# The last expert's second product in two passes: seven token tiles chunk by chunk, then the eighth alone from weight halves kept on chip

**Profiler page.** One profiled execution on the slowest core, in us unless ns is written; L12 is line 12 of the kernel. 1 busy time (PEld: TensorE's weight loads), 2 busy tenths in 40 slices (PEclk: granted clock), 3 DMA queues, 4 the chain that ended last, 5 costly groups with the idle time before them and its releaser, 6 DMA issues.

```text
span 1523.8 us, 18932 instructions
## 1 busy us (share of the span) xinstructions
PE 1467.0 (96%) x6759; PEld 1199.9 (79%) x6759; DVE 1005.5 (66%) x1687; ACT 729.8 (48%) x986; POOL 190.4 (12%) x161
## 2 busy tenths in 40 slices
PE   8994699999999999999999999999999999999995
PEld 6773577888888888888888888888888888888884
DVE  5666677678746785668657774678567864776432
ACT  5773444365435544454445443554445444544322
POOL 0000300211011301102020301130110202030003
PEclk9997799999999999999999999999999999999998
DMA  6874656494116431525143511543152515251104
GB/s 218 240 194 111 166 179 229 124 187 118 56 55 139 92 85 51 145 65 118 42 131 77 132 56 59 135 101 87 49 146 61 112 42 141 67 125 56 42 28 56
DMA packets 166252, 164.40 MB, mean 108 GB/s; under 512 B 109584, under 2 KB 109712, under 8 KB 165136
## 3 DMA queue, kind: packets, MB, share of 16 engines
q1 hardware_dynamic: 151632, 121.24, 28.8%
q0 software_dynamic: 14528, 41.95, 12.7%
HBM read 112.82 MB, written 33.55 MB: 96 GB/s over the span
## 4 chain that ended last, share of the span: by engine, by line
PE 95%; DVE 2%; DMA 1%; POOL 1%; issue 1%; ACT 0%; POOLq 0%; SPq 0%; DVEq 0%; ACTq 0%
PE BBt L1664 20%; PE Pt L1664 20%; PE BBt L1604 18%; PE Pt L1604 17%; PE BBt L1593 5%; PE Pt L1548 5%; PE BBt L1401 5%; PE Pt L1432 1%; PE BBt L1413 1%; PE Pt L1444 1%; DMA XB<-in_xT 0%; POOL out L544 0%; DVE XF L989 0%; DVE OH L1110 0%; PE BBt L1577 0%
## 5 line engine op out<-in xcount | busy, mean ns | idle before, releaser
L1664 PE MATMUL Pt<-RG 128*128 128x512 f32 x1344 | 324.2, 389 | 0.0
L1664 PE MATMUL BBt<-RG 128*128 128x512 f32 x1344 | 323.5, 390 | 0.0
L1664 PEld LDWEIGHTS BBt<-RG 128*128 128x128 f32 x1344 | 251.7, 188 | 54.7 <-issue 2.7
L1664 PEld LDWEIGHTS Pt<-RG 128*128 128x128 f32 x1344 | 251.9, 188 | 53.0 <-issue 0.5
L1604 PE MATMUL BBt<-XT,RG 128*128 128x512 f32 x1176 | 281.1, 390 | 0.0
L1604 PE MATMUL Pt<-XT,RG 128*128 128x512 f32 x1176 | 279.1, 389 | 0.0
L1604 PEld LDWEIGHTS Pt<-XT,RG 128*128 128x128 f32 x1176 | 220.7, 188 | 45.8
L1604 PEld LDWEIGHTS BBt<-XT,RG 128*128 128x128 f32 x1176 | 220.0, 188 | 46.0
L1234 DVE TENSOR_TENSOR RG<-RAW,RG 128x512 fp32r<-128x512 f32 x112 | 77.6, 693 | 195.5 <-ACT RG L767 194.8
L767 ACT ACTIVATE RG<-RAW 128x512 fp32r<-128x512 f32 x112 | 70.7, 631 | 272.1 <-PE BBt L1664 269.6
L1238 DVE TENSOR_TENSOR RG<-H,RG 128x1024 fp32r<-128x1024 f32 x112 | 137.3, 1226 | 28.7 <-ACT RG L771 27.2
(11 more groups left out here) (223 smaller groups left out, 1556.4 us busy)
## 6 DMA issues: line engine op xcount, KB each, us to landing
RAW<-in_W SPq DMA_DIRECT2D x224, 256.0 KB
W1R<-in_W SPq DMA_DIRECT2D x32, 256.0 KB, 3.8
W2R<-in_W SPq DMA_DIRECT2D x32, 256.0 KB, 3.3
y_rows<-XR SPq DMA_DIRECT2D x32, 256.0 KB, 2.6
XB<-in_xT SPq DMA_DIRECT2D x7, 1024.0 KB, 5.2
B<-in_b SPq DMA_DIRECT2D x8, 256.0 KB, 7.5
WTraw<-in_WT SPq DMA_DIRECT2D x4, 256.0 KB, 6.9
XB<-in_xT SPq DMA_DIRECT2D x4, 256.0 KB, 7.5
```

Source lines behind the costliest of these rows:

```text
L1664: last = mm((Pt, BBt)[t // 4][:, t % 4, :], hslot(j)[:, a, hcol(t):hcol(t) + 128], w2slot(j)[:, d, :], start=(j == 0 and m == 0), stop=(j ...
```

**Timings so far.**

| | us |
|---|---|
| median of 3 runs | 1524.93 |
| lowest and highest of them | 1524.18, 1525.83 |
| time of the profiled execution | 1526.02 |
| its span, first to last instruction | 1523.8 |
| PE busy in it | 1467.0 (96%) |
| DVE, ACT, POOL busy in it | 1005.5, 729.8, 190.4 |

**Reference program.**

```python
y = clip((x * styles) @ weight.T * dcoefs + bias, -256, 256)
scores = softmax(y @ Wr, axis=-1)
G, idx = top_k(scores.T, 1024)              # 8 experts x 1024 tokens
h = gelu(y[idx] @ W1 + b1)                  # 512 -> 2048
X_e = h @ W2 + b2                           # 2048 -> 512
out = x + zeros.at[idx].add(G[..., None] * X_e)
```

**Patch.** For the last expert (`n = 6`) only:

- `chunk(j)` works on the tiles 0 to 6; `s_Bc` is raised after tile 6.
- After chunk 15 a new pass `last_tile(j)`, `j = 0..15`, makes tile 7: for each `j` its three matmuls, all into `BBt[3]`.
- For that pass the weight halves are kept: chunks 0 to 13 write and read them in `WK`, which lies over `XT` (its 14 places are assigned in the order in which the last group stops using the parts of `XT`), and chunks 14 and 15 in the two slots of `RG` as before.
- Tile 7's hidden values are split once more, into `HK`, 128 tokens for each `j`: `tail_hi(j)` on ACT and `tail_lo(j)` on DVE, 16 of each. `HK` lies over the first 256 columns of row `j` of `H`, and so waits for `s_hlo` of chunk `j`. Each stands one chunk later in its engine's list.
- The eight `gated_bias` of this expert stand one by one behind chunks 8 to 15 instead of in two groups of four behind 14 and 15; they and the results of `evac` lie in `H` (`bg`, `ob`) instead of `BGx` and `OBx`, which overlap `HK`.

```diff
+        WK = at("WK", 0, [128, 14, 2, 512], f32r)
+        HK = at("HK", 108, [128, 16, 2, 512], f32r)
...
+        def wk(jj):
+            j = jj % 16
+            if jj < 16 * (NX - 1) or j >= 14:
+                return w2slot(j)
+            return WK[:, (2, 10, 6, 8, 12, 4, 0)[j // 2] + j % 2, :, :]
+        def hk(j):
+            return HK[:, j, 0, 0:256].rearrange("p (l n) -> p l n", l=2)
+        def bg(n, t):
+            return BGx[:, t, :] if n < NX - 1 else H[:, t, 512:1024]
+        def ob(n, t):
+            return OBx[:, t, :] if n < NX - 1 else H[:, 8 + t, 512:1024]
...
-                    scatter(8 + 8 * n + t, n + 1, t, OBx[:, t, :])
+                    scatter(8 + 8 * n + t, n + 1, t, ob(n, t))
...
+            def tail_hi(j):
+                eng.wait_ge(s_hlo, 16 * (NX - 1) + j + 1)
+                eng.activation(hk(j)[:, 0, :], H[:, j, 384:512], ACT.Copy).then_inc(s_th, 1)
...
-                    if j >= 14:
+                    if n == NX - 1:
+                        tail_hi(j - 1)
+                        if j >= 8:
+                            gated_bias(n, j - 8)
+                    elif j >= 14:
...
+            def tail_lo(j):
+                eng.wait_ge(s_th, j + 1)
+                eng.tensor_tensor(hk(j)[:, 1, :], H[:, j, 384:512], asf(hk(j)[:, 0, :]),
+                                  ALU.subtract).then_inc(s_tl, 1)
...
-                if j < 15 and t == 7:
+                if j < 15 and t == (7 if n < NX - 1 else 6):
                     last.then_inc(s_Bc, 1)
+            def last_tile(j):
+                eng.wait_ge(s_tl, j + 1)
+                for m, (a, d) in enumerate(((0, 0), (0, 1), (1, 0))):
+                    last = mm(BBt[:, 3, :], hk(j)[:, a, :], wk(16 * (NX - 1) + j)[:, d, :],
+                              start=(j == 0 and m == 0), stop=(j == 15 and m == 2))
+                if j == 15:
+                    last.then_inc(s_yt, 1)
...
-                chunk(16 * n, range(1, 8))
+                tiles = 8 if n < NX - 1 else 7
+                chunk(16 * n, range(1, tiles))
                 for j in range(1, 16):
-                    chunk(16 * n + j, range(8))
+                    chunk(16 * n + j, range(tiles))
+            for j in range(16):
+                last_tile(j)
```

More of the change, by code:

```diff
@@ L339, in adaln_moe_kernel @@
         s_Bc = sem("s_Bc")
+        s_th = sem("s_th")
+        s_tl = sem("s_tl")
         s_yt = sem("s_yt")
@@ L766, in chunk_hi @@
                 eng.wait_ge(s_raw[u % 3], 32 * (u // 3 + 1))
-                eng.activation(w2slot(j)[:, 0, :], RAW[:, u % 3, :, :].rearrange("p b n -> p (b n)")
+                eng.activation(wk(jj)[:, 0, :], RAW[:, u % 3, :, :].rearrange("p b n -> p (b n)")
                                [:, 512 * (j % 2):512 * (j % 2) + 512], ACT.Copy).then_inc(s_v2h, 1)
@@ L777, in gated_bias @@
                     eng.wait_ge(s_imc, e + 1)
-                eng.activation(BGx[:, t, :], B2[:, e % 2, :], ACT.Copy, scale=G[:, e, t:t + 1]).then_inc(s_bg, 1)
+                eng.activation(bg(n, t), B2[:, e % 2, :], ACT.Copy, scale=G[:, e, t:t + 1]).then_inc(s_bg, 1)
             eng.wait_ge(s_cst, 5)
@@ L853, in _ @@
                     hi_S(8 * n + 8)
+                else:
+                    tail_hi(15)
         @block.vector
@@ L1233, in chunk_lo @@
                 eng.wait_ge(s_v2h, jj + 1)
-                eng.tensor_tensor(w2slot(j)[:, 1, :], RAW[:, u % 3, :, :].rearrange("p b n -> p (b n)")
-                                  [:, 512 * (j % 2):512 * (j % 2) + 512], asf(w2slot(j)[:, 0, :]),
+                eng.tensor_tensor(wk(jj)[:, 1, :], RAW[:, u % 3, :, :].rearrange("p b n -> p (b n)")
+                                  [:, 512 * (j % 2):512 * (j % 2) + 512], asf(wk(jj)[:, 0, :]),
                                   ALU.subtract).then_inc(s_v2l, 1)
@@ L1244, in evac @@
                 eng.wait_ge(s_bg, 4 + 8 * n + t + 1)
-                eng.scalar_tensor_tensor(OBx[:, t, :], (Pt, BBt)[t // 4][:, t % 4, :], G[:, e, t:t + 1],
-                                         BGx[:, t, :], ALU.mult, ALU.add).then_inc(s_ob, 1)
+                eng.scalar_tensor_tensor(ob(n, t), (Pt, BBt)[t // 4][:, t % 4, :], G[:, e, t:t + 1],
+                                         bg(n, t), ALU.mult, ALU.add).then_inc(s_ob, 1)
             def evac_add():
@@ L1359, in _ @@
                         sums(8 * n + 8)
+                    if n == NX - 1:
+                        tail_lo(j - 1)
+                if n == NX - 1:
+                    tail_lo(15)
                 if n + 1 < NX:
@@ L1664, in chunk @@
                         last = mm((Pt, BBt)[t // 4][:, t % 4, :], hslot(j)[:, a, hcol(t):hcol(t) + 128],
-                                  w2slot(j)[:, d, :], start=(j == 0 and m == 0), stop=(j == 15 and m == 2))
+                                  wk(jj)[:, d, :], start=(j == 0 and m == 0), stop=(j == 15 and m == 2))
                     if j == 15:
                         last.then_inc(s_yt, 1)
-                if j < 15 and t == 7:
+                if j < 15 and t == (7 if n < NX - 1 else 6):
                     last.then_inc(s_Bc, 1)
+            def last_tile(j):
[5 more added lines that the diff above has]
+                    last.then_inc(s_yt, 1)
             for q in range(4):
```

**Forecast.** PE was busy for 96% of the span, so only the 16.7 us tail of eight scatters behind it could shrink. The eighth scatter's start (-7.49) and landing (-0.2) gave 1524.93 - 7.7 = 1517.2 us, range 1515.2 to 1520.2.

**Outcome.**

| | before | changed |
|---|---|---|
| median, 6 runs each | 1525.39 us | 1516.59 us |
| lowest and highest | 1524.18, 1526.71 | 1515.88, 1517.84 |
| span of the profiled execution | 1523.8 | 1514.3 |

(The median of the kernel before was 1524.93 when the prediction was made; with three more runs it is 1525.39. Against it the gain is 8.8 where 7.7 was forecast, so 1.1 us of gain are still to be explained.)

The account below looks back on a forecast made before the run.

Parts of the forecast that it names:

- Term 1: At chunk 1 of the last expert, PE waits for the chunk's halves and ends 0.68 us later.
- The added work at nothing: In the last expert's chunks, added copies, biases and differences on ACT and DVE cost no time, within 1.39 us of slack.
- the rival of the long chain: In tile 7's pass, 48 matmuls into one bank each wait for the one before: 18.7 us, 1525.0 in all; chance 0.05.
- Term 2: At the end, the last expert's eighth scatter starts at 1509.44 against 1516.93, 7.49 us earlier.
- Term 3: At the end, the eighth scatter lands 0.2 us sooner after its start, from a backlog of 0 to 0.45.
- a lone scatter lands much sooner: At the end, the last scatter's data take 1.46 us, not 1.91, with no backlog: 0.9 off 6.87, time 1516.5; chance 0.10.
- POOL as the bound: At the end, seven scatters beside PE and DVE take 17.6 us, the eighth starts at 1512.1, time 1520.1; chance 0.06.
- The handshake: In the last expert's chunks, added ACT and DVE work beyond 1.39 us slack is paid 14 times, up to 1528.5; chance 0.05.

Follow-up runs that it names:

- experiment 3: The changed kernel with tile 7's three matmuls of chunk 0 put back into chunk 0: 1516.57 us against 1516.59, later 1516.00 against 1515.64 beside it.
- experiment 4: The changed kernel with one, then two, more 128x1024 copies on ACT in each last-expert chunk from 2 on: 1517.2 us and 1519.36 us.

**Why the prediction was right, and where it was not.**

**Term 1, +0.68: right.** The change takes cover from exactly one wait, chunk 1's, whose halves hang on the last gelu. Measured +0.70; the wait of 0.81 is where it was said to be, and experiment 3 gets 0.67 back by giving the cover back.

**The added work at nothing: right.** The small copy takes 0.29 and the small difference 0.28. PE waits nowhere behind chunk 1, and experiment 4 shows that 0.95 us more would still be free. The pass into one bank runs at full pace: its first 42 matmuls take 1505.44 - 1495.92 = 9.52 us, 0.2267 each, which settles the rival of the long chain.

**Term 2, -7.49: right, -7.54.** First scatter forecast near 1494.5, measured 1493.63 in a trace that runs 0.86 earlier from before chunk 0 on; gap before the eighth 2.26, forecast 2.3; from the end of the evacuation to the scatter 0.79, where 0.85 was taken.

**Term 3, -0.2: mis-sized, -1.10.** This is the step that failed. I read the time of one scatter's data as 15.30 / 8 = 1.91, up to the point where the share leaves 1.00, and from it a backlog of at most 0.45 at POOL's pace. The data's end with its stragglers, at about 1522.2, is what the last semaphore waits for. The landing comes some 0.5 us behind that end, 5.77 us behind the eighth scatter's start before and 4.72 after: the difference of 1.05 is the whole of it but for the rounding of the spans. A lone scatter's data run from 2.0 to about 4.25 us behind its start, 2.25 and not 1.91, so at POOL's pace of 1.85 each one overlaps the next, and the last of eight is done up to 1.0 later than a lone one.

The rival "a lone scatter lands much sooner" (0.10) came nearest to this, with 5.97 us from start to end where 5.77 and 5.64 were measured. The landing explains the gain beyond the forecast: 0.9 of the 1.1 us. But the rival's working is not borne out: it had the lone data at the best rate of the tail, in 1.46 us, and they took 2.25. A lone scatter is not faster; the last of eight is later than I read. That the time came out only 0.6 from the forecast is in part luck: the gain was 1.1 larger than forecast, and the median before that the forecast started from was 0.46 below that of six runs.

By my estimate from the Trainium skill (DMA: Bandwidth & Descriptors, "Anatomy of one DMA — SWDGE (gpsimd) path") a lone scatter would land 2.6 us behind the end of its work on POOL. The seven traces with a lone last scatter have 3.07 to 3.31, so the estimate is some 0.5 to 0.7 us short of them. The end of the span by it, 5.4 us behind the start, is nearer to the measured 5.64 to 5.94 of the changed orders only because the ending was taken as 1.3 and is 1.06 there.

**The rivals that did not come.** POOL as the bound: its seven scatters beside PE took 1.54 each. The handshake: the slack was as read; its price, "paid 14 times", was wrong by a factor of two, since a ring of two slots pays an excess once in two chunks. At 1.94 us added, 0.55 over the slack, the price would be about 7 x 0.55 = 3.9 us, and the gain would not have been gone.

**What to carry to other kernels.**

When several results become ready together and each then needs a slow step on another engine, finish all but one early and keep one for last: its work covers the others' steps if it is long enough, and what remains is one step, with an empty queue. Before shortening a stage, look for the one place in it that was covered with nothing to spare, and leave the old length there. And where runs differ by more than the effect, find in the traces the point behind which they no longer differ, and measure from it.

**What the runs showed of the hardware.**

- An adding indirect DMA of 128 rows of 2 KB, alone in its queue: its data start 2.0 us behind its start on POOL and end at 4.0 to 4.25, and it has landed at 4.61 to 4.85 (seven traces). With one, two and three in front at a pace of 1.85 us it landed at 5.10, 5.33 and 5.45 (one trace each), with seven at 5.58 and 5.77.
- Its price on POOL hardly depends on the rows: 1.54 us for 128, 1.44 and 1.42 for 64.
- With two slots between a producer and PE, an excess of about 0.5 us over the slack cost 0.46 us in two chunks: PE's weight loads waited 0.53 to 0.55 at every second chunk and, up to chunk 11, not at the others.
- In fourteen traces the first 280 us varied by up to 4.8 us between executions (first scatter at 277.9 to 282.7); the 1142 us behind them, up to the last expert's second product, by 0.3.
